# A two-layer graph attention kernel: the first layer's start rearranged, and a third of its negative products moved to GpSimd

## The chip, the cores and the metric

The kernel runs on one core of a Trainium2 chip. The metric is the device time of one execution in microseconds; three runs of the kernel before gave 1488.16, 1489.86 and 1489.89, median 1489.86.

## What is computed

Two graph attention layers over 8192 nodes with 128 features and one dense 8192 x 8192 adjacency of zeros and ones, a residual and a layer norm behind each. In short:

```
h = x @ W.T + b_W                                    # layer 0
e = leaky_relu((h @ a1)[:, None] + (h @ a2)[None, :] + b_a, 0.2)
x = layernorm(x + softmax(where(adj > 0, e, -9e15), axis=1) @ h)
H = x @ W_fc + b_fc                                  # layer 1, no leaky relu
x = layernorm(x + softmax(where(adj > 0, (H @ w1)[:, None] + (H @ w2)[None, :] + b_att, -1e9), axis=1) @ H)
```

A softmax row of layer 0 splits into two sums over neighbours: where the score is positive, exp factors into a row part and a column part exp(s2), and where it is negative, into a row part and exp(0.2 s2). So the attention product is a product of two 0/1 masks with features that are scaled beforehand, once per kind ("positive", "negative"), and the row parts come in at the end.

## The kernel before

Nodes are taken in 64 tiles of 128 rows. For each tile TensorE multiplies two 0/1 masks (the stationary operand) with two sets of weights, 64 blocks of 128 x 258 each (`multiply`, L1156): a weight is the scaled feature as a high and a low fp16 half with a denominator column. 128 products make a tile of layer 0, 64 one of layer 1.

The order of work of every engine is written out by hand; engines meet at semaphores, and each engine runs its list in order. SyncE (SP) issues nearly all loads and stores, in order too.

**Feature stage** (first 42 us). x comes in 16 chunks of 512 rows through four buffers (`load_x`), three of them between each of four quarters of tile 0's adjacency. TensorE, per chunk: `transpose_x`, `make_h` (features and both scores of a node), `spread_s2` (scores as a row over all partitions). ScalarE copies transposed x (`copy_xT`) and spread scores (`copy_s2`) out of PSUM and makes flag rows of tile 0 (`make_present`, one per quarter). VectorE copies scores, adds the bias b_W to the features (`take_h`) and takes the largest absolute value; for the tile's first half it also makes the branch row (which neighbours have a positive score). The products of the bias with the score vectors (`small_products`) stand in TensorE's queue behind the second chunk's transposes.

**Setup.** A reduction over all partitions on GpSimd, some small steps, two exponentials on ScalarE, and the scale factors are there (`scaled`).

**Weight stage** (about 45 to 106 us). Eight groups of eight blocks, from the last to the first. For each: a product of features and factors per kind (`products` on VectorE; of the negative kind VectorE makes groups 0, 3 and 6, ScalarE by `y_neg` the other five in eight small products each), the high half on ScalarE (`hi_halves`), the low half on VectorE (`low_half`). Between them stand the masks of tiles 0 to 3: on ScalarE `make_present` and `make_signs` (listed in `flags_beside`), on VectorE `make_branch`, `make_edges_low`, `make_edges_high`, `make_codes`, which pack a tile's edges into codes; SP turns the codes by a DMA transpose, and VectorE unpacks them (`make_masks`, eight instructions at L789). TensorE takes a group's share of tile 0 when both its low halves are made (`share`, L1209), and the shares of tile 1 behind groups 5, 6 and 7; tile 1's masks are made in the step of group 5. Tile 2's masks are unpacked over tile 1's and tile 0's space as the shares release it.

**Loop.** From tile 2 on each engine has an `iteration` per tile. VectorE, in the one of tile n: masks of tile n+1, codes of n+2, `fold_tile` of n-1 (accumulators to features, residual, statistics), the branch row of n+3, the second layer's features of n-2 (`finish_h1`), `normalise` of n-1, low edges of n+3. GpSimd makes the reciprocal deviation between the last two (`inverse_std`, L1072 and L1074) and adds up features (`add_h`, L1078). ScalarE: `copy_acc`, four flag rows, two sign rows (which wait for codes of the tile before), and a copy of transposed features (`copy_x1T`, L514) in their midst. The residual rows of x come by SP (`residual`), which waits for the fold of two tiles before.

## Time and profile before

| | |
|---|---|
| median of 3 runs | 1489.86 us |
| profiled execution, its own time | 1489.88 us |
| its span, first to last instruction | 1488.1 us |
| busy share of the span: TensorE, VectorE, ScalarE, GpSimd | 97%, 82%, 62%, 17% |
| mean DMA rate over the span | 234 GB/s |

The span is taken on the chip by the hardware profiler. PE is TensorE's products, PEld its loads of stationary operands, DVE VectorE, ACT ScalarE, POOL GpSimd; SPq and ACTq are DMA issues of these queues. Idle time of an engine costs nothing where another ends last. A VectorE or ScalarE instruction's recorded time overlaps the next one's by some 0.08 us, so durations along a queue are taken from start to start. PEclk is the clock that TensorE was granted, as a share of 2.4 GHz. A releaser named by a row is inferred from semaphores.

### The profile page before, as it was taken

The page shows a single profiled execution, that of the slowest core. Times are in us where ns is not written, and L with a number is a line of the kernel's source. Part 1 is how long each engine was busy: PE and PEld are TensorE (multiplying, and loading weights), DVE is VectorE, ACT ScalarE, POOL GpSimd, SP SyncE. Part 2 cuts the span into 40 slices and gives each one's busy share as a digit, 9 for nine tenths or more (in the row PEclk, how much of TensorE's full clock was granted, in tenths as well). Part 3 has the DMA queues.
Part 4 walks back from the last instruction along what each step waited for, and adds up shares of the span by engine and source line. Part 5 has one row for each costly group of instructions (what it writes and reads, how often), then busy time and mean ns, then how long its engine had stood idle before and what let it go on. Part 6 is the DMA issues. An engine that isn't in the chain of part 4 may idle for free.

```text
span 1488.1 us, 36363 instructions
## 1 busy us (share of the span) xinstructions
PE 1442.9 (97%) x12874; PEld 1269.7 (85%) x12874; DVE 1222.7 (82%) x2796; ACT 923.5 (62%) x853; POOL 257.3 (17%) x327
## 2 busy tenths in 40 slices
PE   8669999999999999999999999999999999999998
PEld 7557888888888888888888888888788888888886
DVE  5989898888888889888888888877777777777775
ACT  6999888888888888888888888863001000010000
POOL 0002121212212122121222212121110001000010
PEclk9889999999999999999999999999999999999999
DMA  8579999999999999999999999951211111111110
GB/s 274 176 244 351 338 353 345 330 353 339 337 346 314 360 329 362 340 324 357 339 345 327 352 332 350 318 152 51 64 55 56 59 53 55 55 54 58 53 55 23
DMA packets 173626, 348.85 MB, mean 234 GB/s; under 512 B 78752, under 2 KB 124448, under 8 KB 140832
## 3 DMA queue, kind: packets, MB, share of 16 engines
q1 hardware_dynamic: 172592, 348.24, 71.8%
q10 hardware_dynamic: 1008, 0.26, 0.1%
q8 instruction: 16, 0.26, 0.1%
q14 instruction: 10, 0.08, 0.0%
HBM read 302.32 MB, written 29.36 MB: 223 GB/s over the span
## 4 chain that ended last, share of the span: by engine, by line
PE 90%; DVE 5%; ACT 2%; DMA 1%; issue 1%; POOL 1%; ACTq 0%; DVEq 0%; POOLq 0%
PE psum L1156 57%; PE psum L1246 30%; PE psum L1171 1%; ACT present L475 1%; PE psum L1124 1%; PE psum L1209 1%; DMA adj_in<-in_adj 1%; DVE masks L789 0%; PE psum L1165 0%; DMA b_sb<-in_b_col 0%; ACT edges L483 0%; PE psum L1112 0%; DVE edges L699 0%; DVE scratch L264 0%; DVE edges L690 0%
## 5 line engine op out<-in xcount | busy, mean ns | idle before, releaser
L1156 PE MATMUL psum<-wts_neg,masks 128*128 128x258 f16 x3968 | 883.3, 274 | 0.0
L1156 PE MATMUL psum<-wts_pos,masks 128*128 128x258 f16 x3968 | 883.2, 273 | 0.0
L475 ACT ACTIVATE present<-adj_in,sig_bias 128x2048 fp8e3<-128x2048 int32 x256 | 503.9, 1991 | 3.2 <-issue 1.9
L1156 PEld LDWEIGHTS psum<-wts_pos,masks 128*128 128x128 fp8e4 x3968 | 387.4, 98 | 50.2
L1156 PEld LDWEIGHTS psum<-wts_neg,masks 128*128 128x128 fp8e4 x3968 | 386.2, 97 | 51.2
L1246 PE MATMUL psum<-s_row,masks 128*128 128x258 f16 x3584 | 412.5, 273 | 2.9 <-DVE masks L789 2.9
L1246 PEld LDWEIGHTS psum<-s_row,masks 128*128 128x128 fp8e4 x3584 | 349.7, 98 | 55.5 <-issue 3.4
L1072 POOL TENSOR_TENSOR veps<-mv,eps 128x1 f32<-128x1 f32 x128 | 152.1, 1189 | 1145.9 <-DVE mv L845 1145.9
L789 DVE TENSOR_SCALAR masks<-words 128x1024 uint16<-128x1024 uint16 x768 | 269.1, 419 | 76.0 <-DMA words<-codes 37.7
L483 ACT ACTIVATE edges<-s_row,neg_thr 128x2048 int8<-128x2048 f32 x128 | 255.1, 1994 | 54.7 <-DVE codes L704 54.7
L632 ACT ACTIVATE acc<-psum,scale_first 128x258 f32<-128x258 f32 x64 | 30.5, 477 | 402.9 <-PE psum L1246 396.4
L673 DVE TENSOR_SCALAR edges<-s_row,thr 128x4096 uint8<-128x4096 f32 x63 | 148.1, 2351 | 0.1
L851 DVE TENSOR_SCALAR scratch<-scratch,mv,rstd 128x128 f32<-128x128 f32 x128 | 53.2, 416 | 75.7 <-POOL rstd L1074 70.1
L699 DVE SCALAR_TENSOR_TENSOR edges<-edges 128x1024 uint32<-128x1024 uint32 x64 | 78.5, 1226 | 6.6
L962 DVE SCALAR_TENSOR_TENSOR words<-present 128x1024 uint16<-128x1024 uint16 x64 | 78.1, 1220 | 1.2
L690 DVE SCALAR_TENSOR_TENSOR edges<-edges,present 128x1024 uint32<-128x1024 uint32 x64 | 77.8, 1216 | 0.6 <-ACT present L475 0.6
L682 DVE TENSOR_TENSOR edges<-present,edges 128x1024 uint32<-128x1024 uint32 x64 | 77.6, 1213 | 0.0
L1074 POOL TENSOR_TENSOR rstd<-veps,minus_half 128x1 f32<-128x1 f32 x128 | 72.0, 562 | 10.0
L1246 PE MATMUL psum<-wts_neg,masks 128*128 128x258 f16 x512 | 67.3, 273 | 0.0
L831 DVE TENSOR_TENSOR scratch<-acc 128x258 f32<-128x258 f32 x128 | 53.8, 420 | 10.5 <-ACT acc L633 8.0
L1209 PE MATMUL psum<-wts_neg,masks 128*128 128x258 f16 x128 | 35.0, 311 | 23.1 <-DVE wts_neg L280 11.5
L1246 PEld LDWEIGHTS psum<-wts_neg,masks 128*128 128x128 fp8e4 x512 | 49.9, 98 | 7.3
(146 smaller groups left out, 884.9 us busy)
## 6 DMA issues: line engine op xcount, KB each, us to landing
adj_in<-in_adj SPq DMA_DIRECT2D x256, 1024.0 KB, 6.8
words_dram<-words SPq DMA_DIRECT2D x64, 256.0 KB, 6.2
present<-words_dram SPq DMA_DIRECT2D x64, 256.0 KB, 2.6
xh_dram<-scratch SPq DMA_DIRECT2D x64, 128.0 KB, 6.3
masks<-in_x SPq DMA_DIRECT2D x16, 256.0 KB, 4.4
x_res<-in_x SPq DMA_DIRECT2D x64, 64.0 KB, 5.8
x_res<-xh_dram SPq DMA_DIRECT2D x64, 64.0 KB, 1.8
out<-scratch SPq DMA_DIRECT2D x64, 64.0 KB, 1.6
```

Source lines behind the costliest of these rows:

```text
L475: nc.scalar.activation(present[:, q, :].bitcast(FLAG), adj_in[:, q, :], ACT.Sigmoid, bias=sig_bias[:, 0:1], scale=64.0, saturate=False).th ...
L483: nc.scalar.activation(edges[:, q, :].bitcast(I8), s2_row[:, q * CH:(q + 1) * CH], ACT.Sign, bias=neg_thr[:, ds(t, 1)]).then_inc(signs_mad ...
L673: nc.vector.tensor_scalar(edges[:, 0:2, :].rearrange("p q c -> p (q c)"), s2_row[:, 0:2 * CH], thr[:, ds(t, 1)], NEG_BYTE, ALU.is_gt, ALU. ...
L682: nc.vector.tensor_tensor(to, present[:, 0:2, :].rearrange("p q c -> p (q c)").bitcast(U32), to, ALU.bitwise_and).then_inc(edges_low, 1)
L690: nc.vector.scalar_tensor_tensor(to, to, POS_BITS, present[:, 2:4, :].rearrange("p q c -> p (q c)").bitcast(U32), ALU.bitwise_xor, ALU.bit ...
L699: nc.vector.scalar_tensor_tensor(of[:, 0], of[:, 1], 2, of[:, 0], ALU.logical_shift_left, ALU.bitwise_or).then_inc(pairs_made, 1)
L789: return nc.vector.tensor_scalar(dst[:, QK * q:QK * (q + 1)].rearrange("p k i -> p (k i)").bitcast(U16), src.rearrange("p k i -> p (k i)") ...
L962: nc.vector.scalar_tensor_tensor(flat, words_in[:, b, :], 1, words_in[:, b, :], ALU.logical_shift_right, ALU.bitwise_or).then_inc(any_made, 1)
L1072: nc.gpsimd.tensor_tensor(veps[:, :], mv[:, b, 1:2], eps[:, :], ALU.add).then_inc(veps_s, 1)
L1074: nc.gpsimd.tensor_tensor(rstd[:, b:b + 1], veps[:, :], minus_half[:, :], ALU.pow).then_inc(done, 1)
L1156: last = nc.tensor.matmul(acc_ps[b][kind][:, 0:COLS], stationary(masks[:, b, kind], j), wts[:, j, :], start=(n == 0), stop=(n == TILES - 1))
L1246: done = nc.tensor.matmul(to[:, 0:COLS], stationary(mask, j), wts[:, j, :], start=(j == GJ * first), stop=(j == GJ * last + GJ - 1))
```

## The change

- SP loads w0 and a12 first (they were in ScalarE's queue), then x chunks 0 to 5, and then a quarter of tile 0's adjacency ahead of every further four chunks (two at the end). x has sixteen places, under the positive weights, so no load of it waits.
- TensorE runs nine products of zeros before its first input. Transposed x has three PSUM banks in place of two. The product of bias and score vectors goes behind the tenth chunk's transposes.
- Scores are spread behind the last chunk. ScalarE copies three of the 16 chunks of scores before the two exponentials of the setup, 13 after them, and then comes to the high half of group 0.
- The features are taken without the bias (VectorE nine chunks, ScalarE seven). GpSimd adds the bias to the residual rows of each tile (`add_bias`), since the attention weights of a row sum to one; `fold_tile` waits for that.
- Tile 0's branch row, low edges, sign rows and last flag row move from the feature stage and the setup into the weight stage. The mask work of the other tiles shifts by a group.
- Negative products: VectorE groups 0, 1, 3; GpSimd 2, 4, 6; ScalarE 5 and 7. GpSimd's for group 6 waits for group 4's low half, as its buffer is used twice.

```diff
-        neg_on_dve = (0, 3, 6)
+        neg_on_dve = (0, 1, 3)
+        neg_on_pool = (2, 4, 6)
+        h_on_dve = (1, 3, 4, 5, 8, 9, 12, 13, 14)
...
+            for dst, src in ((w0_sb[:, :], w0), (a12_sb[:, :], a12)):
+                sp.dma_start(dst, src).then_inc(const_in, 16)
+            load_x(0, 6)
+            for q in range(QUARTERS):
+                sp.dma_start(adj_in[:, q, :], adj_v[0, 0, :, q, :]).then_inc(adj_landed[q], 16)
+                load_x(6 + 4 * q, min(10 + 4 * q, CHUNKS))
...
+            for c in range(CHUNKS + 3):
+                if c < CHUNKS:
+                    copy_xT(c)
+                if c >= 3 and c - 3 not in h_on_dve:
+                    copy_h(c - 3)
+                if c in (6, 10, 14):
+                    make_present(c // 4 - 1, 0)
             nc.scalar.activation(veps[:, :], sig_bias[:, 0:1], ACT.Exp)
-            for c in range(CHUNKS - 4, CHUNKS):
+            for c in range(3):
                 copy_s2(c)
-
             act.wait_ge(bias_ready, 1)
             nc.scalar.activation(v[:, 0, :], s12[:, :, 1], ACT.Exp, bias=cst[:, 3:4])
             nc.scalar.activation(v[:, 1, :], s12[:, :, 1], ACT.Exp, bias=cst[:, 4:5], scale=SLOPE).then_inc(exp_out, 1)
-            act.wait_ge(s2_copied, CHUNKS)
-            make_signs(2, 0)
-            make_signs(3, 0)
+            for c in range(3, CHUNKS):
+                copy_s2(c)
...
             flags_beside = (
+                ((S_, 2, 0), (S_, 3, 0), (P_, 3, 0)),
                 ((P_, 0, 1), (P_, 1, 1)), ((S_, 2, 1), (P_, 2, 1)), ((S_, 3, 1), (P_, 3, 1)),
                 ((P_, 0, 2), (P_, 1, 2)), ((S_, 2, 2), (P_, 2, 2)), ((S_, 3, 2), (P_, 3, 2)),
-                ((P_, 0, 3), (P_, 1, 3)), ((S_, 2, 3), (P_, 2, 3)))
+                ((P_, 0, 3), (P_, 1, 3)))
...
+            dve.wait_ge(h_added, 1)
+            dve.wait_ge(s2_copied, CHUNKS // 2)
+            make_branch(0)
             for n in range(NG):
                 g = NG - 1 - n
                 if n + 1 < NG:
                     products(n + 1)
-                if n == 0:
-                    make_edges_high(0)
-                    make_codes(0)
-                if n == 2:
+                if n in (0, 2, 5):
+                    make_edges_low((0, 2, 5).index(n))
+                if n == 3:
                     make_masks(0)
-                if n in (1, 3, 6):
-                    if n > 1:
-                        make_edges_high(n // 3)
-                        make_codes(n // 3)
-                    make_branch(1 + n // 3)
-                if n in (2, 4, 7):
-                    make_edges_low((2, 4, 7).index(n) + 1)
-                if n == 5:
+                if n in (1, 4, 7):
+                    make_edges_high(n // 3)
+                    make_codes(n // 3)
+                    make_branch(n // 3 + 1)
+                if n == 6:
                     dve.wait_ge(lo_neg, early)
                     make_masks(1)
...
+            def add_bias(n, u=0):
+                b = n % 2
+                pool.wait_ge(x_res_landed[b], 16 * (u + n // 2 + 1))
+                nc.gpsimd.tensor_tensor(x_res[:, b, :], x_res[:, b, :], b0_row[:, :], ALU.add).then_inc(x_biased, 1)
+
+            pool.wait_ge(scaled, 1)
+            for n in neg_on_pool:
+                if n >= early + 2:
+                    pool.wait_ge(lo_neg, n - 1)
+                product(nc.gpsimd, slots_neg[n], 1, NG - 1 - n, h_all).then_inc(y_neg_pool, 1)
+            pool.wait_ge(bias_in, 16 * BIASES)
+            for t in range(2):
+                add_bias(t)
             pool.wait_ge(hsum_done, 1)
...
                 for k in range(2):
                     t = 2 * u + k + 1
+                    add_bias(k + 2, u)
                     inverse_std(t, 1 - k, stats_made, veps_made, rstd_made)
...
+            pe.wait_ge(dve_const, 1)
+            for _ in range(WARM):
+                nc.tensor.matmul(warm_ps[:, 0:P], rep[:, :], rep[:, :], start=True, stop=True)
+            score_weights()
             pe.wait_ge(eye_in, 16)
-            for c in range(CHUNKS + 3):
+            for c in range(CHUNKS + 2):
                 if c < CHUNKS:
                     transpose_x(c)
-                if c == 1:
-                    small_products()
-                if 2 <= c < CHUNKS + 2:
+                if c >= 2:
                     make_h(c - 2)
-                if c >= 3:
-                    spread_s2(c - 3)
+                if c == 9:
+                    score_biases()
+            for c in range(CHUNKS):
+                spread_s2(c)
```

## Rows read from the trace of the kernel before

**Rows 1.** Sums by stretch: busy us of each engine, clock, DMA share, GB/s.
```profile
45.00:106.10 61.10, 38.17 (x280) 31.45 (x279) 59.62 (x90) 60.65 (x76) 0.21 (x1) 0.80 0.58 197
400.00:800.00 400.00, 400.00 (x3635) 354.42 (x3633) 349.70 (x720) 349.89 (x249) 91.95 (x84) 1.00 1.03 340
```
**Rows 2.** Chain of waits, one chunk: start us, us, what.
```profile
16.37 0.90 PE psum L1124 x8
17.26 0.44 PE psum L1135 x4
17.70 0.44 PE psum L1112 x4
```
**Rows 3.** Timeline of TensorE, first transposes: start us, us, instruction [idle before].
```profile
4.46 1.99 PE L1112 MATMUL psum<-eye_sb,masks 128*128 128x128 f32 x8 [4.46 <-DMA masks<-in_x]
```
**Rows 4.** Timeline of VectorE: last chunk's scores, and the step before the exponentials.
```profile
40.80 0.16 DVE L657 COPY s<-psum 128x8 f32<-128x8 f32 x1
...
43.96 0.14 DVE L741 TENSOR_SCALAR cst<-cst 128x1 f32<-128x1 f32 x1
```
**Rows 5.** Timeline of ScalarE, 40 to 112 us.
```profile
41.67 1.15 ACT L465 COPY s_row<-psum 128x512 f32<-128x512 f32 x2 [0.29 <-PE psum L1135]
...
48.42 1.04 ACT L274 ACTIVATE wts_pos<-scratch 128x1024 f16<-128x1024 f32 x1
...
50.73 1.28 ACT L475 ACT_TABLE_LOAD   x1
...
55.83 2.43 ACT L524 ACTIVATE masks<-wts_neg,vK 128x128 f32<-128x128 f32 x8
...
110.14 1.99 ACT L475 ACTIVATE present<-adj_in,sig_bias 128x2048 fp8e3<-128x2048 int32 x1
```
**Rows 6.** Timeline of VectorE, weight stage.
```profile
60.34 0.19 DVE L269 COPY wts_pos<-dn 128x16 f16<-128x16 f16 x1
...
62.76 1.22 DVE L264 TENSOR_TENSOR scratch<-wts_neg,vK 128x1024 f32<-128x1024 f32 x1
...
65.03 2.76 DVE L789 TENSOR_SCALAR masks<-words 128x1024 uint16<-128x1024 uint16 x8
...
72.41 1.22 DVE L690 SCALAR_TENSOR_TENSOR edges<-edges,present 128x1024 uint32<-128x1024 uint32 x1
...
75.72 2.35 DVE L673 TENSOR_SCALAR edges<-s_row,thr 128x4096 uint8<-128x4096 f32 x1
```
**Rows 7.** Timeline of TensorE: start of group 5's share, full level, the stall.
```profile
92.72 0.37 PE L1209 MATMUL psum<-wts_neg,masks 128*128 128x258 f16 x1 [5.46 <-DVE wts_neg L280]
...
97.58 0.27 PE L1209 MATMUL psum<-wts_pos,masks 128*128 128x258 f16 x1
...
146.09 0.80 PE L1171 MATMUL psum<-w_sb,rep 128*128 128x128 f32 x2 [3.40 <-ACT rep L514]
```
**Rows 8.** Sums by stretch, 18 to 28 us.
```profile
18.00:28.00 10.00, 10.00 (x93) 10.00 (x92) 8.09 (x19) 8.87 (x12) 0.00 (x0) 1.00 1.00 365
```
**Rows 9.** GpSimd: by line (ns min/median/max, first, last us); timelines with VectorE.
```profile
L1072 POOL TENSOR_TENSOR veps<-mv,eps x128: 191/193/2280, 118.4 to 1484.9; 128x1 f32<-128x1 f32 x128
L1072 POOLq MODIFY_POOL_CONFIG  x2: 11/11/11, 56.8 to 56.9; - x2
...
140.57 1.37 POOL L1078 TENSOR_TENSOR h_rhs<-h_rhs,scratch 128x128 f32<-128x128 f32 x1 [5.70 <-DVE scratch L863]
...
422.79 0.46 POOL L1078 TENSOR_TENSOR h_rhs<-h_rhs,scratch 128x128 f32<-128x128 f32 x1
...
140.41 1.22 DVE L690 SCALAR_TENSOR_TENSOR edges<-edges,present 128x1024 uint32<-128x1024 uint32 x1
141.73 1.29 DVE L699 SCALAR_TENSOR_TENSOR edges<-edges 128x1024 uint32<-128x1024 uint32 x1
...
422.79 0.54 DVE L851 TENSOR_SCALAR scratch<-scratch,mv,rstd 128x128 f32<-128x128 f32 x1
```
**Rows 10.** Timeline of VectorE: masks in the long stretch.
```profile
425.34 2.77 DVE L789 TENSOR_SCALAR masks<-words 128x1024 uint16<-128x1024 uint16 x8 [0.88 <-DMA words<-codes]
```

More of the change, by code:

```diff
@@ L282, in low_half, with wait_h @@
                 slot.rearrange("p (j d) -> p j d", d=D), ALU.mult, ALU.add)
+        def wait_h(engine, c):
+            if c in h_on_dve:
+                engine.wait_ge(h_out_dve, h_on_dve.index(c) + 1)
+            else:
+                engine.wait_ge(h_out_act, c + 1 - sum(d < c for d in h_on_dve))
         def stationary(mask, j):
@@ L293, in _, with load_x @@
         def _(sp):
[L294 to L306 removed]
+            def load_x(first, last):
+                for c in range(first, last):
+                    sp.dma_start(x_in[:, c].rearrange("p (k e) d -> p k (e d)", e=2), x_chunks[c]).then_inc(
+                        x_in_landed[c], 16)
+            for dst, src in ((w0_sb[:, :], w0), (a12_sb[:, :], a12)):
[4 more added lines that the diff above has]
+                load_x(6 + 4 * q, min(10 + 4 * q, CHUNKS))
             for dst, src in ((w1_sb[:, :], w1), (b1_row[:, :], b1.to_broadcast([P, D])),
@@ L525, in y_neg @@
                 last.then_inc(y_neg_act, 1)
-                act.wait_ge(y_neg_act, n + 1 - sum(m <= n for m in neg_on_dve))
+                act.wait_ge(y_neg_act, n + 1 - sum(m <= n for m in neg_on_dve + neg_on_pool))
             def hi_halves(n):
@@ L642, in _ @@
         def _(dve):
+            nc.vector.memset(rep[:, :], 0.0).then_inc(dve_const, 1)
             nc.vector.memset(sig_bias[:, :], -32.0).then_inc(dve_const, 1)
@@ L708, in _ @@
                 take_h(c)
[L709 to L723 removed]
+                if c >= 1:
+                    largest_h(c - 1)
+                if c == 10:
+                    score_constant()
+            largest_h(CHUNKS - 1)
             steps = [0]
@@ L1192, in iteration @@
                 multiply(t, b, jobs)
-            pe.wait_ge(later_in, 16 * LATER)
-            pe.wait_ge(h_out, CHUNKS)
+            for c in (CHUNKS - 2, CHUNKS - 1):
+                wait_h(pe, c)
             pe.wait_ge(h_rhs_ready, 4)
```

134 lines of the change are left out of this document (63 added, 71 removed).

## The prediction

> **What bounds the kernel now.** I read the sums by stretch first. From 400 to 800 us TensorE is busy for all 400 of 400 us at the full granted clock, with VectorE at 350 and ScalarE at 350 [rows 1]: that long stretch costs what its products cost, and nothing in the diff changes them. In the stretch 45:106 it is otherwise: TensorE 38.2 of 61.1 us, VectorE 59.6, ScalarE 60.7 [rows 1]. There the two vector engines make the stationary weights (eight groups, a "positive" and a "negative" kind each) and the masks of tiles 0 to 2, both nearly without a gap, and TensorE waits. So the change can only pay by bringing forward the moment from which TensorE runs unbroken. Second, the chain of waits: in the feature stage it runs along TensorE, 0.90 us for a chunk's features, 0.44 for spreading its scores, 0.44 for the next transposes, 1.78 a chunk [rows 2]. Third, the timelines: the unbroken run starts at 92.72, when group 5's low half is made [rows 7], and is broken once, by 3.40 us at 146.09, where the second layer's feature product waits for a ScalarE copy [rows 7]. That copy sits behind a sign row that waits for VectorE's codes of tile 5, so this stall hangs on the VectorE chain that starts with tile 2's masks, and moves with it.
>
> **The feature stage.** Spreading the scores leaves the loop, so a chunk costs TensorE 0.90 + 0.44 = 1.34 us. The bias leaves the path. VectorE (a copy of a feature chunk and a maximum) and ScalarE (transposed chunk, seven feature chunks, three flag rows) both get less than 1.34 us a chunk on average. The first transposes, at 4.46 now [rows 3], start about 1 us later (two small loads stand before x in SP's queue; an estimate, bounds 0 and 2). The nine warming products end some 2 us before, and after a gap the engine ran at the low of its two levels (1.2 of 2.4 GHz) from 92.72 until 97.58: 4.9 us [rows 7]. I take 5.4 us at that level, so 2.7 us of work is done by 11.0. The other 16 x 1.34 - 2.7 = 18.7 end at 29.7. Three flag rows of 1.9 us [rows 5] in ScalarE's queue and the hand-overs at the end cost some 2 us more: the last scores are taken at S = 31.8, against 40.80 now [rows 4]. Loading x at once is hidden as long as the queue delivers: 16 chunks and three quarters of the adjacency, 7.3 MB, at the 365 GB/s of a full stretch [rows 8] take 20 us and are there at about 26, just before the last chunk is due, at 27. Bounds for S: 29.7 with neither loss; 35 if the early, small transfers hold the queue at 300 GB/s and the low level lasts longer.
>
> **From there to the weights.** The chain of small steps stays: now 40.80 to 44.10, 3.3 us [rows 4]. Then two exponentials, 0.5. But 13 score copies now stand on ScalarE between these and the first high half, in the pairs of 1.40 us that the timeline has [rows 5], 9.1 us. The first high half starts at H = 31.8 + 3.3 + 0.5 + 9.1 + 0.1 = 44.8, against 48.42 [rows 5]. Nine microseconds won have become 3.6.
>
> **ScalarE behind H.** Two high halves and two exponentials took 2.31 (48.42 to 50.73), a table load 1.29, a flag or sign row 1.9 (1.99, of which the next covers 0.09), eight small products 2.46 up to the next step [rows 5]. Now both sign rows of tile 0 and its last flag row stand behind group 0: codes of tile 0 can begin at H + 2.31 + 3.8 + 1.29 + 1.9 = H + 9.3 = 54.1. VectorE, whose own queue is shorter by then, waits for that. ScalarE gives three of its five negative groups away, 7.4 us, and takes on 5.7 (those three rows, the signs having stood ahead of H before).
>
> **VectorE from 54.1.** Durations from the timeline [rows 6]: both low halves 2.42, a product 1.14, masks 2.69, codes with their high part 3.31, a branch row 2.27, the low part of the edges like a product (same size, 1.14). In the new order until group 5's low halves: low halves 5 x 2.42 = 12.1; codes 2 x 3.31 = 6.6; branch rows 2 x 2.27 = 4.5; products 5 x 1.14 = 5.7; edges 2 x 1.14 = 2.3; masks 2.7: 33.9 us.
>
> **GpSimd's products.** No row shows one of 128x1024. The add of 128x1 takes 0.191 us at its least, that of 128x128 0.46 [rows 9]: 2.1 ns an element, so 2.3 for 1024. And it does not run beside VectorE: at 140.57 an add ran until 141.94, 0.31 after VectorE's L690 (140.41 + 1.22) had ended, though it takes 0.45; and at 422.79 VectorE's L851, begun with GpSimd's add, ended 0.08 after it [rows 9]. Each waits for the other. Every product holds VectorE for 0 (if they do share) to 2.3 us; I take 2.15, the elements' time. Products 2 and 4 fall before 54.1, where VectorE waits for ScalarE: free. Product 6 may start only behind group 4's low halves, in the middle of the 33.9 us, and the two bias additions right behind it, 0.3 each: 2.75. So group 5's low halves are made at 54.1 + 33.9 + 2.75 = 90.8, against 92.6 (TensorE starts upon them at 92.72 [rows 7]).
>
> The Trainium skill, "SBUF — State Buffer", section "SBUF: two separate sides", says more than these rows: the port pair is locked for a whole instruction, by whoever starts first, also by a VectorE operation with two SBUF inputs. By that rule the sum has the 2.75; read as pieces that let VectorE in between, it would lack most of it.
>
> GpSimd has also just run the reduction over partitions, and now must reconfigure itself ahead of its first product; it did so at 56.8, with its first arithmetic at 118.4 [rows 9], so the rows bound this between nothing and 61 us. Product 2 is first read about 13 us behind H, at 58, some 20 us behind the reduction: up to 18 us cost nothing, and I take that side.
>
> The Trainium skill, "GPSIMD Engine Reference", section "2.1 Instruction dispatch", puts the first call after such a load at about 6 us, with no instruction to be seen. No row here shows it; by it the products are in time.
>
> **TensorE's run.** Group 5's share starts 1.8 us earlier. Tile 1's shares wait for its masks, 1.14 + 2.69 = 3.8 behind, while the share takes 16 x 0.215 = 3.4 at the low level: 0.4 lost. Tile 2 starts 1.4 earlier. Group 7's low halves (90.8 + 3.8 + 2.4 + 3.3 + 2.3 + 2.4 = 105.0) are in time for their share, due near 108.
>
> **The bias in the residual.** Each tile adds one GpSimd add, 0.45, before the deviation's steps. It waits for the residual's load, ahead of the steps behind it in the queue; where it falls into a branch row it makes VectorE's normalisation 0.45 late. In the long stretch VectorE has 0.88 us of waiting for the turned words in an iteration [rows 10], and TensorE does not wait for either. Before the stall at tile 3 nothing hides it: 0.5 once.
>
> **Sum.** 1.4 - 0.5 = 0.9 us earlier. The profiled execution took 1489.88 us (its span 1488.1 and 1.8 around it), practically the runs' median of 1489.86: 1489.0. Changes below 0.2%, 3 us, cannot be told from none here.
>
> **Rivals.** (a) The two engines share after all. VectorE wins 2.75 back, TensorE's gap ahead of group 5's share shrinks to some 3 us and it keeps its full level, 4.9/2 = 2.4 us: 5.1 less, 1484. For it: L699 behind the add at 140.57 took 1.29, only 0.07 longer than L690 of the same size; against it: the add waited nearly the whole of L690. (b) The other side: VectorE, running from one instruction straight into the next, does not let product 6 in until it waits itself, for the negative high half of group 6. That is at 88.1 + 3.8 + 1.2 = 93.1; product 2.3, high half 1.0, low half 1.2, two ScalarE rows 3.8: tile 2's flags at 100.2. Tile 3's last flag row ends nine ScalarE steps later (2.46 + 1.9 + 6 x 1.9), at 116.0 instead of 112.1 [rows 5]; its codes and all behind them come 3.9 later than now, and 0.5 for the bias: 1494.3. It decides from the point where product 6 ends later than 89. Against it: at 140.57 GpSimd got in between two VectorE instructions, but these had a wait between them. (c) S comes late, 35: every microsecond passes through to the end: 1492.2; with the queue's first 10 us at half its rate, 1494. (d) S at 29.7: 1487. (e) The scores' move buys nothing at all, H stays at 48: 1492.
>
> **Chances.** The forecast with its neighbours, (d), (e) and mild (c), 46%, from 1487 to 1492.5. Faster by over 3 us: 28%, (a) 17% and the rest from (d) together with a cheaper product. Slower by over 3: 26%, (b) 12%, strong (c) 10%, a long reconfiguration 4%. Range 1484 to 1495, from (a) to (b).
>
> **What would show it.** Last scores near 32; first high half near 45; codes of tile 0 near 54; GpSimd's products 2.3 long and a VectorE instruction beside each that is 2 us too long; group 5's share near 91; a stall of 3 to 5 us still there at tile 3's feature product. I am wrong if VectorE's instructions keep their length beside GpSimd's products, if product 6 waits longer than one VectorE instruction, or if x is late by more than 3 us.

## The result: 0.25% slower, and the profile after

The changed kernel took 1492.32 us (median of 9 runs, 1490.96 to 1495.12), the kernel before beside it 1489.86. The ratio is 1.0025, its 95% interval 1.0016 to 1.0035: about 3.7 us slower by the ratio, 2.5 by the medians. I had forecast 1489.0 and "no difference" as the likeliest; the time is that of my rivals (c) and (e), 1492.2 and 1492. The profiled execution took 1492.11 us, span 1490.3.

The sums by stretch first, as in [rows 1] (busy time of each engine with its count, then granted clock, DMA share, GB/s), and the first 16 us:

```profile
45.00:106.10 61.10, 38.89 (x306) 33.37 (x307) 58.91 (x73) 56.62 (x58) 12.82 (x6) 0.83 0.53 177
400.00:800.00 400.00, 400.00 (x3634) 354.45 (x3633) 350.35 (x724) 349.08 (x249) 99.73 (x112) 1.00 1.03 341
...
0.00:10.00 10.00, 5.61 (x29) 4.92 (x29) 0.35 (x5) 2.66 (x4) 0.20 (x4) 0.87 0.58 165
10.00:16.00 6.00, 6.00 (x36) 6.00 (x37) 1.20 (x4) 2.24 (x4) 0.00 (x0) 0.64 1.03 384
```

The long stretch is the same. In the weight stage ScalarE has 4 us less to do (60.7 before) and VectorE 0.7 less, GpSimd's instructions span 12.8 us where they spanned 0.2, and TensorE is busy for 38.9 us where it was for 38.2. At the start the queues moved 165 GB/s, 58% of their time busy, against 384 behind it. The timeline of the same execution, in order of time (start, duration, engine, line; in brackets the idle time ahead of it and what ended it):

```profile
7.82 1.12 PE L1147 MATMUL psum<-eye_sb,wts_pos 128*128 128x128 f32 x4 [1.01 <-DMA wts_pos<-in_x]
9.95 1.12 PE L1147 MATMUL psum<-eye_sb,wts_pos 128*128 128x128 f32 x4 [1.01 <-DMA wts_pos<-in_x]
13.44 1.49 PE L1159 MATMUL psum<-h_rhs,scratch 128*128 128x130 f32 x8
...
34.22 0.16 DVE L672 COPY s<-psum 128x8 f32<-128x8 f32 x1
39.00 0.25 DVE L781 TENSOR_SCALAR vK<-v,cst 128x64 f32<-128x64 f32 x1 [1.58 <-ACT v L514]
43.17 1.89 POOL L272 TENSOR_TENSOR masks<-wts_neg,vK 128x1024 f32<-128x1024 f32 x1 [6.69 <-issue]
43.15 2.00 DVE L764 SCALAR_TENSOR_TENSOR zlow<-zM 128x64 f32<-128x64 f32 x1
47.29 1.24 ACT L481 COPY s_row<-psum 128x512 f32<-128x512 f32 x2 [0.21 <-PE psum L1170]
48.40 1.06 ACT L282 ACTIVATE wts_pos<-scratch 128x1024 f16<-128x1024 f32 x1
58.28 1.23 DVE L719 SCALAR_TENSOR_TENSOR edges<-edges,present 128x1024 uint32<-128x1024 uint32 x1 [1.56 <-ACT present L491]
...
87.67 3.97 POOL L272 TENSOR_TENSOR wts_pos<-wts_neg,vK 128x1024 f32<-128x1024 f32 x1 [40.75 <-DVE wts_neg L288]
89.78 1.93 DVE L277 COPY wts_pos<-dn 128x16 f16<-128x16 f16 x1
94.43 0.38 PE L1249 MATMUL psum<-wts_neg,masks 128*128 128x258 f16 x1 [4.77 <-DVE wts_neg L288]
137.47 0.35 DVE L870 TENSOR_SCALAR scratch<-scratch,mv,rstd 128x128 f32<-128x128 f32 x1 [1.12 <-POOL rstd L1092]
148.65 0.79 PE L1211 MATMUL psum<-w_sb,rep 128*128 128x128 f32 x2 [4.37 <-ACT rep L529]
```

TensorE waits for x chunks 1 and 2 (1.01 us each); its products have the length of the low level from the first of these waits on and that of the full level again from 14.8. The last scores are taken at 34.22 (40.80 in [rows 4]; my S was 31.8). The first high half starts at 48.40, to 0.02 us where it was [rows 5]: all that the feature stage won is spent on the 13 score copies and on a later start of them. Tile 0's codes begin at 58.28, group 5's share at 94.43 (92.72 in [rows 7]), the stall at tile 3 ends at 148.65 (146.09 in [rows 7]), and the first layer ends about as much later.

### The profile page after: what moved, and what is told of

Same layout as the page of the kernel before. It is cut to its first block, busy times and chain, and to the rows that moved or that the text cites. A ratio compares the mean times of both kernels' runs of the same rounds, so it can differ in the third digit from the quotient of the medians.

```text
span 1490.3 us, 36471 instructions
## 1 busy us (share of the span) xinstructions
PE 1445.3 (97%) x12892; PEld 1271.0 (85%) x12892; DVE 1225.0 (82%) x2787; ACT 919.2 (62%) x836; POOL 289.6 (19%) x394
## 4 chain that ended last, share of the span: by engine, by line
PE 90%; DVE 6%; ACT 2%; DMA 1%; issue 1%; POOL 0%; SPq 0%; ACTq 0%; DVEq 0%; POOLq 0%
PE psum L1196 57%; PE psum L1286 30%; PE psum L1211 1%; PE psum L1159 1%; ACT present L491 1%; DVE masks L808 1%; DMA adj_in<-in_adj 1%; DVE scratch L272 1%; ACT edges L499 1%; PE psum L1147 0%; DMA wts_pos<-in_x 0%; PE psum L1205 0%; DVE wts_pos L288 0%; DVE edges L728 0%; DVE edges L702 0%
## 5 line engine op out<-in xcount | busy, mean ns | idle before, releaser
L1196 PE MATMUL psum<-wts_neg,masks 128*128 128x258 f16 x3968 | 883.0, 274 | 0.0
L1090 POOL TENSOR_TENSOR veps<-mv,eps 128x1 f32<-128x1 f32 x128 | 128.4, 1003 | 501.9 <-DVE mv L864 501.8
L1101 POOL TENSOR_TENSOR x_res<-x_res,b_row 128x128 f32<-128x128 f32 x64 | 51.4, 804 | 586.2 <-DMA x_res<-in_x 586.2
L1286 PE MATMUL psum<-wts_neg,masks 128*128 128x258 f16 x512 | 67.3, 273 | 0.0
```

Of the source, the lines that this page charges most:

```text
L1090: nc.gpsimd.tensor_tensor(veps[:, :], mv[:, b, 1:2], eps[:, :], ALU.add).then_inc(veps_s, 1)
L1196: last = nc.tensor.matmul(acc_ps[b][kind][:, 0:COLS], stationary(masks[:, b, kind], j), wts[:, j, :], start=(n == 0), stop=(n == TILES - 1))
L1286: done = nc.tensor.matmul(to[:, 0:COLS], stationary(mask, j), wts[:, j, :], start=(j == GJ * first), stop=(j == GJ * last + GJ - 1))
```

## Experiments

Every ratio is to the kernel before, beside which each ran in five rounds; 0.001 is 1.5 us.

### What made S late

**1.** The three small loads of the biases out of ScalarE's start, into SP's queue behind chunk 9.

```diff
-                (eye_sb...), (h_rhs[:, 0:D], w0t, w0t_in), (b0_sb[:, :], b0_col, bias_in),
-                (ba_sb[:, :], ba...), (b0_row[:, :], b0...),
+                (eye_sb...), (h_rhs[:, 0:D], w0t, w0t_in),
...
                 load_x(6 + 4 * q, min(10 + 4 * q, CHUNKS))
+                if q == 0:
+                    # b0_sb, ba_sb and b0_row, each by sp.dma_start
```

> The changed kernel, with its three small loads of the bias and of b_a (b0_col, ba, b0_row) taken out of ScalarE's start and put into SP's queue behind x chunks 6 to 9; their two users move three chunks later. Theory: in the changed kernel these small loads share the first ten microseconds with x chunks 0 to 2 (which landed at 6.04, 7.78, 9.90 us instead of 4.3 to 6.0 before), TensorE starts late and pauses for them at its low clock level, and S, the last scores, is 2.4 late (34.2). Expected: x chunks 0 to 2 landed by about 7, S at 29 to 31.5, first high half H at 43 to 46 instead of 48.4, and the whole kernel 3 to 5 us faster than the changed kernel: 1488 to 1490, ratio to before 0.998 to 1.000. Rival 1, x is slowed by the queue that issues it (six issues in a row) whatever else is loaded: S stays at 34, ratio 1.0025. Rival 2, S moves but a later engine bounds (VectorE's queue up to tile 0's codes): S at 31 and codes of tile 0 less than 1 us earlier, ratio above 1.0015.

Measured: 1494.87 us, ratio 1.0051 (1.0037 to 1.0064). Half of the theory came true, and the other half taught more:

```profile
5.35 2.11 PE L1150 MATMUL psum<-eye_sb,wts_pos 128*128 128x128 f32 x12
7.30 1.06 PE L1162 MATMUL psum<-h_rhs,scratch 128*128 128x130 f32 x8
...
22.53 0.66 PE L1150 MATMUL psum<-eye_sb,wts_pos 128*128 128x128 f32 x4 [4.24 <-DMA wts_pos<-in_x]
24.99 1.94 PE L1162 MATMUL psum<-h_rhs,scratch 128*128 128x130 f32 x8
```

TensorE starts at 5.35 and does a chunk's features in 1.06 at once (1.94 at the low level). But where the small loads now stand, ahead of chunk 10, TensorE waits 4.24 us for that chunk, and behind the pause it works at the low level again: S 35.65.

**5.** The same loads behind all of x, and what is made from them on VectorE behind the first products. TensorE's product of bias and score vectors goes behind the second chunk of scores.

```diff
             for q in range(QUARTERS):
+                if q == 3:
+                    # b0_sb, ba_sb and b0_row, each by sp.dma_start
                 sp.dma_start(adj_in[:, q, :], ...)
...
             denominators((0, 1))
+            score_constant()
+            thresholds(0, TILES)
             row_exponents()
```

> The changed kernel with the three small loads (b0_col, ba, b0_row) in SP's queue behind all 16 x chunks, and the score constant and thresholds made from them behind the first products instead of in the feature loop. In the first experiment these loads left x chunks 0 to 2 early (TensorE started at 5.35 at its full level) but stopped the queue for 4.2 us where they stood, ahead of chunk 10. Theory: the three loads, made of 128 small pieces each, cost the queue 4 us wherever they stand, so behind x nothing waits for them: S at 29 to 31, first high half at 43 to 45 instead of 48.4, codes of tile 0 at 53 to 55.5 instead of 58.3, and 3 to 5 us faster than the changed kernel: ratio to before 0.998 to 1.0005. Rival 1, x itself comes too slowly behind the adjacency quarters whatever the small loads do: S at 33 or later, ratio 1.0015 or more. Rival 2, S moves and VectorE's queue holds the codes at 57 or later: ratio 1.0015 or more with S below 31.

Measured: 1489.52 us, ratio 1.0007 (0.9998 to 1.0016), 2.7 us faster than the changed kernel.

```profile
5.35 2.36 PE L1149 MATMUL psum<-eye_sb,wts_pos 128*128 128x128 f32 x12
29.90 0.16 DVE L675 COPY s<-psum 128x8 f32<-128x8 f32 x1
44.28 1.06 ACT L282 ACTIVATE wts_pos<-scratch 128x1024 f16<-128x1024 f32 x1
54.16 1.23 DVE L722 SCALAR_TENSOR_TENSOR edges<-edges,present 128x1024 uint32<-128x1024 uint32 x1 [0.98 <-ACT present L494]
90.31 0.38 PE L1251 MATMUL psum<-wts_neg,masks 128*128 128x258 f16 x1 [4.78 <-DVE wts_neg L288]
122.28 2.77 DVE L807 TENSOR_SCALAR masks<-words 128x1024 uint16<-128x1024 uint16 x8 [1.52 <-DMA words<-codes]
134.93 0.35 DVE L869 TENSOR_SCALAR scratch<-scratch,mv,rstd 128x128 f32<-128x128 f32 x1 [1.12 <-POOL rstd L1094]
140.44 1.22 DVE L722 SCALAR_TENSOR_TENSOR edges<-edges,present 128x1024 uint32<-128x1024 uint32 x1
146.40 0.79 PE L1213 MATMUL psum<-w_sb,rep 128*128 128x128 f32 x2 [5.82 <-ACT rep L532]
```

S 29.90, H 44.28 (the first high half), codes 54.16, group 5 at 90.31, where I had forecast 31.8, 44.8, 54.1 and 90.8. So the loads were what S lacked. That H comes out right is partly luck: S is 1.9 us earlier than I said, at my lower bound of 29.7, and the way from S to H 1.4 us longer. Yet the kernel is not faster than the one before. It leads by 2.4 us at group 5 and by nothing at the end of the stall (146.40 against 146.09). That is the second question, below.

**6.** As 5, with `WARM = 0`.

> The kernel with the small loads last, and without the nine warming products. Theory: with x early the warming is worth what the low clock level costs at the start; TensorE would run its first some 5 us at the low level and do 2.7 us less: S 1.5 to 2.7 later than with the warming (a part of it may hide behind the x chunks' own arrival), ratio higher by 0.001 to 0.002. Rival, the arrival of x sets S: S within 0.5 us of the kernel with warming, same ratio.

Measured: 1488.81 us, ratio 1.0002 (0.9993 to 1.0011). S 30.61, 0.71 later, less than I expected; the first high half at 44.22 and the codes at 54.11 as with the warming. The nine products buy at most 0.7 us at S, which is no more than S scatters (29.79 to 30.71 in the profiled executions of runs 5, 8, 9, 10, 13, 14 and 18, whose feature stage is the same), and nothing at the end.

### What GpSimd's products cost

**2.** Group 6 to VectorE: `neg_on_dve = (0, 1, 3, 6)`, `neg_on_pool = (2, 4)`.

> The changed kernel with GpSimd's third product (group 6) made by VectorE instead. Theory: in the changed kernel that product and the two bias additions cost VectorE 2.4 us of standing still (a copy of 1.93 instead of 0.20 at 89.78, and two that are 0.3 and 0.4 too long), and the product on VectorE costs 1.14: group 5's low halves 1.0 to 1.5 earlier (92.8 to 93.3 instead of 94.3), ratio to before 1.0014 to 1.0018. Rival 1, the product's late end (91.64) holds ScalarE for 1.66 and tile 2's and 3's flags behind it, as in my case of a starved GpSimd: then the gain is 2 us or more, ratio 1.001 or less. Rival 2, nothing of this is on the path: ratio stays 1.0025.

**3.** All three to VectorE: `neg_on_dve = (0, 1, 2, 3, 4, 6)`, `neg_on_pool = ()`.

> The changed kernel with all three of GpSimd's products made by VectorE. Theory: the first two products stop VectorE for 3.4 us (two small setup instructions of 2.00 and 1.83 us in place of 0.23 and 0.22), but VectorE then waits 1.56 for ScalarE's flag row at tile 0's codes (58.28) anyway, so that they are nearly free; on VectorE the product for group 2 is hidden in the same wait and that for group 4 costs 1.14 behind it. So this kernel is about 1.1 us slower than the one with group 6 alone on VectorE: ratio 1.0022 to 1.0026, codes of tile 0 still at 58.3. Rival, the stops of 3.4 us pass through to the end: this kernel is 1 us or more faster than that one, ratio 1.001 or less, and codes of tile 0 come earlier than 57.5.

Measured: 1492.6 us, ratio 1.0023 (1.0014 to 1.0032), and 1494.16, 1.0035 (1.0023 to 1.0047). The profiled executions differ in S by a microsecond (35.25, 34.10), so the stretch from tile 0's codes to the end of group 5's low halves tells more. It took 36.0 in the changed kernel (58.28 to 94.28), 35.5 in run 2 (59.49 to 94.97) and 36.5 in run 3 (57.62 to 94.10). So GpSimd's making group 6 costs 0.5 more than VectorE's making it, half of the least that I expected, and group 4 on VectorE costs 1.0 (I said 1.1). The ratios cannot tell differences of this size. Products 2 and 4 are free on GpSimd, as predicted: without them VectorE only waits longer at the codes, 3.25 in place of 1.56, for the same flag row.

**8.** As 5, with group 6 on VectorE.

> The kernel with the small loads last, and group 6's negative product on VectorE instead of GpSimd. Theory: as in the second experiment, where from tile 0's codes to group 5's low halves it took 35.5 us instead of 36.0, 0.5 us faster than the kernel with the small loads last: ratio lower by 0.0003, inside the interval; by the trace, 35.3 to 35.7 us from the start of tile 0's codes to the end of group 5's low halves. Rival, with everything 4 us earlier another engine bounds there (ScalarE's flags): no difference in that stretch.

Measured: 1488.5 us, ratio 0.9991 (0.9982 to 1.0000); the stretch took 35.5.

### What moving the scores cost

**4.** The changed kernel with scores in the loop, one PSUM bank for them.

```diff
+                if c >= 3:
+                    spread_s2(c - 3)
-            for c in range(CHUNKS):
-                spread_s2(c)
```

> The changed kernel with its scores spread and copied inside the feature loop again, as before (one PSUM bank for them up to the twelfth chunk, so that x has two), so that no score copy stands between the setup and the first high half; tile 0's branch row, low edges and sign rows stay in the weight stage. By the rows: TensorE 1.78 a chunk, S about 39.0; H about S + 5.7 = 44.7 instead of 48.4. Theory A (what bounds is the sum of work that VectorE has in front of tile 0's codes): VectorE starts its products 4 us later than in the changed kernel, GpSimd's two products now stop it for 3.8 us while it has work, and tile 0's codes come at 60.5 to 62 instead of 58.3, although H is earlier: 2 to 3.5 us slower than the changed kernel, ratio 1.004 to 1.005. Theory B (what bounds is H and ScalarE's row behind it): codes of tile 0 at about 55, 3 us faster than the changed kernel, ratio 1.0000 to 1.001.

Measured: 1508.97 us, ratio 1.0135 (1.0117 to 1.0154). This one does not tell the theories apart: with one bank twelve of TensorE's spreads in the loop waited 0.38 to 0.93 us for the copy before (a timeline row):

```profile
21.33 0.62 PE L1175 MATMUL psum<-eye_sb,s 128*128 128x128 f32 x4 [0.88 <-ACT s_row L484]
```

S came to 51.35, where I had counted on 39.0.

**7.** As 5 and with the scores in the loop, now with two banks for them and two in place of three for transposed x; the thresholds are made ahead of the first products again.

> The kernel with the small loads last, and with the scores spread and copied inside the feature loop as in the kernel before (now with two PSUM banks for them; the earlier try with one bank made TensorE wait 0.39 to 0.9 a chunk for the copy before and told nothing of the order). TensorE 1.78 a chunk: S about 36, first product at 40.5, first high half at 41.7. Theory A (VectorE's work in front of tile 0's codes bounds, which starts only when S is there): codes at first product + 17.3 as in that try, 57 to 58, later than with the scores behind the loop (53 to 55.5): 2 to 4 us slower than that kernel. Theory B (the score copies between the setup and the first high half are what the change lost, so taking them away gives it back): codes at H + 10 = 52 to 53, and 1 to 2.5 us faster than that kernel.

Measured: 1493.81 us, ratio 1.0042 (1.0029 to 1.0056), 5 us slower than 5.

```profile
35.13 0.17 DVE L675 COPY s<-psum 128x8 f32<-128x8 f32 x1 [0.82 <-PE psum L1161]
42.15 1.06 ACT L282 ACTIVATE wts_pos<-scratch 128x1024 f16<-128x1024 f32 x1 [1.81 <-DVE scratch L272]
57.82 1.22 DVE L722 SCALAR_TENSOR_TENSOR edges<-edges,present 128x1024 uint32<-128x1024 uint32 x1
```

Theory A, to the number in the codes (57 to 58 expected); in time it is 5 us where I had said 2 to 4. H is 2.1 earlier than in 5 and tile 0's codes 3.7 later, without a wait ahead of them: VectorE's own work sets them once it has the branch row and low edges there too. My case (e), "the scores' move buys nothing at all", is therefore wrong with this mask order, though H did stay where it was.

### Where an earlier weight stage goes

**9.** As 8, GpSimd's bias addition behind the deviation; **10.** that, and ScalarE's copy of tile 1's transposed features ahead of the second flag row; **11, 12.** the kernel before and the changed one with that copy move alone.

```diff
-                    add_bias(k + 2, u)
                     inverse_std(t, 1 - k, stats_made, veps_made, rstd_made)
+                    add_bias(k + 2, u)
...
                     make_present(0, n + 3, u)
+                    if n == 3:
+                        copy_x1T(1)
                     make_present(1, n + 3, u)
...
-                    if n == 3:
-                        copy_x1T(1)
```

> The kernel with the small loads last and group 6 on VectorE, and in GpSimd's loop the bias addition put behind the reciprocal deviation instead of ahead of it. In the kernel without this swap the addition for tile 2's residual started at 133.59, when that load had landed, and VectorE's normalisation of tile 1 waited 2.53 us for the deviation behind it (0.71 in the kernel before). Theory: that wait goes back to 0.7, tile 5's codes and the ScalarE copy that ends TensorE's stall at tile 3 come 1.8 earlier (146.3 to 144.5), ratio lower by 0.0012 than 0.9991: 0.997 to 0.9985. Rival, the turned words and the adjacency loads, which VectorE and ScalarE waited for there too (1.62, 2.14), hold the copy at 146 whatever GpSimd does: ratio unchanged at 0.9991.

> That kernel, and with ScalarE's copy of tile 1's transposed features moved ahead, from behind tile 6's first sign row to behind its first flag row. Theory: TensorE's stall at tile 3 (6.33 us without these two edits) is a matter of order alone: the copy stands behind a sign row that waits for VectorE's codes of tile 5, while its own input is there some 5 us earlier. Moved, the stall is under 1 us, and as the masks of tiles 4 and 5 are ready 3 us or more ahead, TensorE keeps it: 5 to 6 us faster than without the two edits, ratio 0.995 to 0.9965. Rival, VectorE's chain and the adjacency loads set the pace up to tile 6, and TensorE waits the same time at the masks of tiles 4 to 6: ratio 0.998 or more.

> The kernel before with that one move of ScalarE's copy. Theory: its stall of 3.40 us at tile 3 becomes less than 0.5: ratio 0.9975 to 0.9985. Rival, the time comes back as waits for masks of tiles 4 to 6: ratio 0.9995 or more.

> The changed kernel with that one move of ScalarE's copy. Theory: its stall of 4.37 becomes less than 0.5, 4 us off: ratio 0.9995 to 1.0003, and against the kernel before with the same move it is 1.6 us slower (TensorE came to the stall at 144.28 here and at 142.69 there). Rival, the changed kernel is later by what the stall's end is later (2.56 us) even without the stall: 2.5 us or more slower than the kernel before with the move.

Measured: 1487.55 us, 1.0001 (0.9991 to 1.0011); 1488.67, 0.9997 (0.9988 to 1.0006); 1490.02, 1.0012 (1.0003 to 1.0020); 1494.33, 1.0038 (1.0024 to 1.0051). Run 8's wait for the deviation:

```profile
134.85 0.34 DVE L869 TENSOR_SCALAR scratch<-scratch,mv,rstd 128x128 f32<-128x128 f32 x1 [2.53 <-POOL rstd L1094]
```

In 9 it fell to 0.71 as expected, and the stall from 6.33 to 3.81; the times do not tell it from 8, so the gain of 1.8 us that I expected is not there. In 10 to 12 the theory fell: the stall at tile 3 is gone and comes back one tile later, as 4.20 us in 10, 5.54 in 11 and 5.2 in 12, where TensorE waits for VectorE's normalisation of tile 2, and that for a store.

**13.** As 10, with half of the adjacency of tiles 5 to 8 loaded (the other half keeps older data); **14.** as 10, with that store ahead of the turned words in SP's queue; **15, 16.** the kernel before and the changed one with copy and store early.

```diff
-                sp.dma_start(adj_in[:, q, :], adj_v[..., q, :]...)
+                part = CH // 2 if 5 <= n <= 8 and isinstance(u, int) else CH
+                sp.dma_start(adj_in[:, q, 0:part], adj_v[..., q, 0:part]...)
...
+                if n == 3:
+                    store_xh(0)
                 if turned and n > 2:
                     turn_words(n + 2, u)
-                if n == 3:
-                    store_xh(0)
```

> The kernel of the tenth experiment (small loads last, group 6 on VectorE, bias addition behind the deviation, tile 1's feature copy early), with only half of the adjacency of tiles 5 to 8 loaded (the other half keeps older data, so that their masks are not the reference's). There TensorE waits 4.20 us at tile 4 for VectorE's normalisation of tile 2, which waits for a store. Theory L (the adjacency loads, which keep the DMA engines busy from 100 to 160 us, set when words, stores and flags arrive): with 8 MB, some 23 us of loading, less, the store and the turned words land earlier, the wait falls below 1.5 us, and the kernel is 2.5 to 4 us faster: ratio 0.997 to 0.9985 against 0.9997. Theory O (the order of SP's queue: the store stands behind the turning of tile 5's words, which waits for VectorE's codes): the wait stays at 3.5 to 4.5 us and the ratio within 0.0005.

> The kernel of the tenth experiment, with the first store of tile 0's features and residual moved in SP's queue ahead of the turning of tile 5's words. There the store was issued at 146.7 and VectorE's normalisation of tile 2, and with it TensorE's transposes in tile 4, waited for it until 151.9. Theory O: issued at some 142 to 143 the store lands 4 us earlier, TensorE's wait of 4.20 falls below 1 us: ratio 0.9965 to 0.998 against 0.9997. Theory L: the store lands hardly earlier, or the wait appears at the masks of tile 5 or 6, since their loads are no earlier: ratio 0.999 or more.

> The kernel before with the feature copy and the store both early. With the copy alone its wait went from 3.40 at tile 3 to 5.54 at tile 4 and the ratio was 1.0012. Theory O: both waits gone, 3 to 4 us faster than before: ratio 0.9975 to 0.998. Theory L: the wait reappears at the masks of tiles 5 or 6: ratio 0.9995 or more.

> The changed kernel with the feature copy and the store both early. Theory O: 4 us faster than the changed kernel, ratio 0.9995 to 1.0003, and 1.6 to 2.5 us slower than the kernel before with the same two moves, by what its group 5 is later (1.7). Theory L: ratio 1.002 or more.

Measured: 13: 1483.85 us, ratio 0.9962 (0.9948 to 0.9976). 14: 1486.94, 0.9981 (0.9970 to 0.9991). 15: 1489.66, 1.0002 (0.9993 to 1.0011). 16: 1492.37, 1.0023 (1.0014 to 1.0032). By the ratios neither theory has all of it: 13 gains more than theory L said, 14 lies just above theory O's range and below L's, 15 and 16 lie where L said. The timelines of run 10, the issue of the store and the instruction that waits for it:

```profile
146.73 0.57 SPq L355 DMA_DIRECT2D xh_dram<-scratch  x1
151.53 0.35 DVE L869 TENSOR_SCALAR scratch<-scratch,mv,rstd 128x128 f32<-128x128 f32 x1 [3.35 <-DMA xh_dram<-scratch]
```

Run 14, the same two:

```profile
141.44 0.43 SPq L355 DMA_DIRECT2D xh_dram<-scratch  x1
151.59 0.35 DVE L869 TENSOR_SCALAR scratch<-scratch,mv,rstd 128x128 f32<-128x128 f32 x1 [4.32 <-DMA xh_dram<-scratch]
```

Issued 5.3 us earlier, the store is there at the same moment. It is not so in the other two pairs: counted from the start of group 5's share, the instruction that waits for the store starts 3.4 us earlier in 15 than in 11 and 1.7 earlier in 16 than in 12, TensorE's longest wait falls from 5.54 to 2.13 and from 5.19 to 3.29, and the ratio is lower by 0.0010 and 0.0015. Run 13, the same instruction, and the stretch from 120 to 140 in run 10 and in run 13:

```profile
149.32 0.47 DVE L870 TENSOR_SCALAR scratch<-scratch,mv,rstd 128x128 f32<-128x128 f32 x1 [0.17 <-POOL rstd L1095]
```

```profile
120.00:140.00 20.00, 20.00 (x184) 17.72 (x183) 17.67 (x44) 17.94 (x16) 4.24 (x5) 1.00 1.04 385
```

```profile
120.00:140.00 20.00, 19.91 (x181) 17.32 (x178) 17.08 (x41) 18.07 (x16) 3.73 (x4) 1.00 0.85 239
```

With half the loads the wait for the store is gone and the kernel 5 us faster; each of its five executions (1482.88 to 1485.85) is faster than any of run 10's. So the loads delay the store, as theory L says, and its place in the queue counts as well in two pairs of three. But the 5 us are not the wait. TensorE from 140 to 160 us, in run 10 and in run 13, and a wait early in the second layer, in run 10 and in run 13:

```profile
140.00:160.00 20.00, 15.80 (x120) 12.78 (x118) 15.84 (x33) 14.87 (x11) 4.44 (x5) 0.83 1.05 370
140.00:160.00 20.00, 16.10 (x142) 13.85 (x143) 18.68 (x42) 16.57 (x12) 5.05 (x6) 1.00 0.82 226
...
1049.23 9.28 PE L1288 MATMUL psum<-s_row,masks 128*128 128x258 f16 x56 [2.91 <-DVE masks L807]
1047.67 6.42 PE L1289 MATMUL psum<-s_row,masks 128*128 128x258 f16 x56 [2.90 <-DVE masks L808]
```

TensorE stands still for 3.9 us of the 20 in place of 4.2, in run 13 in pieces of at most 1.83, and its granted clock is 1.00 in place of 0.83. Early in the second layer the same wait of 2.9 us stands in both, and the same 56 products behind it take 9.28 and 6.42. Of the 4.4 us between the two profiled executions 2.9 are that; up to there run 13 leads by 1.6. No run shows that the loads of tiles 5 to 8 have to do with it.

By the profiled executions run 14's better ratio does not come from the move: TensorE's first block of tile 5's transposes starts at 165.16 there and at 165.15 in run 10.

**17, 18.** Half the loads in the kernel before, and in 5.

> The kernel before with only half of the adjacency of tiles 5 to 8 loaded (the other half keeps older data). Its stall at tile 3 hangs on VectorE's codes of tile 5, which wait little for loads there (no wait on words or loads in VectorE's timeline from 112 to 141), so the stall stays near 3.4 and the kernel gains at most 1 us: ratio 0.9993 to 1. Rival: the loads set the pace of the kernel before as well, 3 us or more off: ratio 0.998 or less.

> The kernel with the small loads last (the fifth experiment, 1.0007), with only half of the adjacency of tiles 5 to 8 loaded. If the loads were what ate its lead of 2.4 us, its codes of tile 5 come 1.5 us or more earlier than its 140.4 and it is 1.5 to 2.5 us faster than the kernel before with half the loads. If VectorE's order or the bias additions ate it, the codes stay at 140 and it is not faster than that kernel.

Measured: 1488.99 us, 0.9994 (0.9985 to 1.0004), and 1488.02, 0.9994 (0.9985 to 1.0002). For the kernel before as expected. In 18 the codes of tile 5 start at 138.29, 2.15 earlier than in 5, as expected; its wait of 1.52 for words is gone and that of 1.12 for the deviation is 0.71. From the start of group 5's share to these codes the kernel before takes 47.69 (47.68 in 17), run 5 50.13, run 18 48.26: three quarters of the loss are gone with half of the loads. One way is the residual's load, which GpSimd's addition and so the deviation wait for; the other, the words, is less sure, since run 6 and the changed kernel have no such wait with all loads and run 13 has one of 1.50 with half. But 18 is not faster than 17, so the second half of what I expected of it failed. Run 17's timeline:

```profile
145.11 0.49 PE L1172 MATMUL psum<-w_sb,rep 128*128 128x128 f32 x2 [3.37 <-ACT rep L515]
152.48 0.27 PE L1166 MATMUL psum<-eye_sb,scratch 128*128 128x128 f32 x1
```

Run 18's:

```profile
144.38 0.80 PE L1214 MATMUL psum<-w_sb,rep 128*128 128x128 f32 x2 [4.48 <-ACT rep L533]
154.43 0.27 PE L1208 MATMUL psum<-eye_sb,scratch 128*128 128x128 f32 x1
```

Of its lead of 1.7 at group 5 (90.03 against 91.76) 0.7 is left at the end of the stall, and it is 2 us behind at tile 4, since the same blocks take 10.05 us after its stall and 7.37 after run 17's. The granted clock of 144 to 148 and 148 to 152 is 0.50 and 0.76 in run 18, and 1.00 in both in run 17.

## Why the prediction was wrong

**The step that failed first: S.** "I take 5.4 us at that level, so 2.7 us of work is done by 11.0." By the trace, these 2.7 us of work (four transposed chunks, one of features) were done at 13.4, and S is 2.4 late by that alone. I had taken loading x to be hidden; in place of that TensorE waited for the first three chunks (used at 6.18, 7.82 and 9.95) and came to the full level only at 14.8. The queue was slow only at the start, 165 GB/s over the first 10 us, while the three small loads were under way; experiment 5 took them away, had 252 GB/s there, and S at 29.90. My case (c) priced "the first 10 us at half its rate" at 1494 and held a strong form of it for a tenth; I had counted the bytes of these loads. That their 128 pieces each are the reason is likely but not shown: no run changed the pieces and kept the bytes.

**H.** S + 13.0 became S + 14.2: the 13 copies began 0.8 later, as the exponentials stood behind a table load and three copies (VectorE's 1.58 at 39.00), and took 0.5 longer. In other runs it was 13.6 to 14.4.

**From H to group 5, right in its sum.** ScalarE's row took 9.9 (9.3), VectorE's stretch 36.0 (36.65). With the 2.4 of S and the 1.2 of H that makes group 5's low halves 3.5 us later than forecast, 94.28 for 90.8, which is about what the time is off by (1492.3 for 1489.0). The lock is there: a VectorE instruction on 128x64 elements (L764), 0.23 in experiment 3 where GpSimd makes no products, took 2.00 beside a product of 1.89 (I had 2.3). The Trainium skill, "SBUF — State Buffer", section "SBUF: two separate sides", says that the ports are held for a whole instruction; the trace agrees, 1.89 us at a time. GpSimd was idle for 6.69 us ahead of its first product, in which it also waited for the scale factors (there at 39.42), so the reconfiguration took at most that, and it cost nothing. "GPSIMD Engine Reference" of the Trainium skill, section "2.1 Instruction dispatch", puts it at about 6 us, which this trace allows.

**Rival (b), a part of it.** Product 6 was asked for at 87.67 and came in only at 89.8, after two VectorE instructions that run without a gap, so my sign "if product 6 waits longer than one VectorE instruction" was met; ScalarE waited 1.66 for it. It ended at 91.64, behind the 89 from which I let this case decide, but well ahead of VectorE's next wait for it, on which its 5.3 us rested: experiment 2 says 0.5. (The case's 100.2 is added up without the low half of 1.2 that it lists, which is VectorE's.)

**The bias: 0.4 here (0.5), more elsewhere.** The normalisation of tile 1 waited 1.12 in place of 0.71. In runs 1, 3 and 8 it waited 2.45 to 2.53, 1.8 more than before: the addition stands ahead of the deviation's steps and waits for the residual's load, which takes 8 to 12 us to land there. I had named that wait and put the addition's own 0.45 in the sum.

**The step that would have failed next: the stall "moves with it".** In 5 a lead of 2.4 at group 5 became nothing at its end, in 8 one of 3.7 became nothing (146.31), and in the changed kernel 1.7 late became 2.6. From the start of group 5's share to the codes of tile 5 four traces of the kernel before's order take 47.68 to 47.70. With the changed order it is 48.5 in the changed kernel and up to 51.35 in run 8, and the difference is mostly waits that the order before does not have: VectorE's for the deviation, and in some runs one of 0.9 to 1.6 for the words. It is not the lead as such that gets lost: runs 1 and 3 reach group 5 at 95.30 and 94.25 and take 51.14 and 50.60. So even with S better than forecast the change gave nothing, which is what 1.0007 says. How far the adjacency loads set these waits is shown by one trace, run 18. The DMA engines' share from 120 to 140 us stood in the trace of the kernel before:

```profile
120.00:140.00 20.00, 20.00 (x185) 17.72 (x183) 17.82 (x43) 19.17 (x15) 4.46 (x5) 1.00 1.03 350
```

**And not in the sum: the level behind a wait.** Behind the stall at tile 3 the same blocks took 10.3 us in the kernel before and 7.4 in run 17, nearly 3 us apart, where my sum came to 0.9. Early in the second layer, at about 1050 us, TensorE waits 2.9 us for masks in all 19 traces that I count (all but run 4's), and the 56 products behind it take 6.42 in six of them (runs 1, 7, 8, 9, 13 and 17), 7.7 to 8.1 in twelve, and 9.28 in run 10. So executions differ by up to 2.9 us there without any difference in the order of work.

**A better kernel?** Runs 8, 9, 10 and 14 (small loads last, group 6 on VectorE) had 0.9991, 1.0001, 0.9997 and 0.9981. Their profiled executions differ by up to 2.9 us in the level behind that wait alone, so I take them together: their mean is 0.9993, some 1 us faster than before, and 4 to 5 faster than the changed kernel. Only run 14's interval is clear of 1, and it was picked out afterwards.

**What stays open.** How much of run 14's gain is more than scatter, where the 1.0 us goes that run 18 loses with half of the loads, and why the level falls behind one stall and not behind an equal one.

## What to carry to other kernels

Do not take a load for free because its bytes are few, and put small loads behind what the first stage waits for. Before crediting an earlier start, look at what else ends near the wait that it shortens, and at each new wait for a load that the new order brings in: here the bias addition waited for one where the DMA share was 1.03. Before reading a difference of 3 us as an effect, look at the granted clock behind every wait in both traces. Work taken out of a stage that TensorE bounds is no gain if the engine that must do it afterwards is the bound of the next stage.

## What the runs showed of the hardware that I had not expected

Three loads of 128 small pieces each (4, 4 and 512 bytes a piece) made TensorE wait 4.24 us for the next chunk of x, where a chunk of 256 KB takes 0.7 us at the 365 GB/s of [rows 8]; in run 5, with them behind all of x, TensorE's longest wait for x, once it has started, is 0.27. The kernel before has the same loads at ScalarE's start, issued at 2.16 to 3.60 behind the first three loads of x, and first uses x at 4.46; in the changed kernel they are issued at 1.67 to 2.65 beside the first six, and x is first used at 6.18. And after stalls of 3.40 and 3.37 us the kernel before and run 17 went on differently: granted clock 0.50 (1.2 GHz) from 148 to 152 in the one, 1.00 (2.4 GHz) in the other, 10.3 and 7.4 us for the same blocks. Single runs of 17 fall in two groups accordingly or by chance, three at 1484.4 to 1485.1 (the profiled one among them, which also has the full level behind the wait at 1050) and nine at 1487.7 to 1490.1.
